# A six-stage transformer kernel: later slots for the state-space output, a head in pieces, experts' loads ahead

**Profiler page.** How to read it: one execution, slowest core, us unless ns; L and a number is a source line. 1 busy time by engine, 2 the same in 40 slices (tenths; PEclk the granted TensorE clock), 3 DMA queues, 4 the chain that set the end, 5 groups by cost and what they waited for, 6 DMA issues and landing times. The chain is left out here.

```text
span 3592.5 us, 60160 instructions
## 1 busy us (share of the span) xinstructions
PE 3001.2 (84%) x21562; PEld 2137.5 (59%) x21563; DVE 2317.3 (65%) x5340; ACT 1660.7 (46%) x3106; POOL 1140.9 (32%) x772
## 2 busy tenths in 40 slices
PE   3888888888868999477589999999979978986997
PEld 2656566666645776244355555555556756876886
DVE  3899898989873444599756666666234435653444
ACT  2666666666642333254314545554324435632332
POOL 1777877777860000000000000000010002234665
PEclk9888888898977999698769999999678988968999
DMA  3121212121102000100011111111021220034553
GB/s 122 48 95 48 94 47 94 47 85 56 64 36 72 15 15 10 46 1 1 23 21 20 20 20 20 20 20 20 1 66 30 51 51 17 1 152 152 183 178 136
DMA packets 59668, 197.30 MB, mean 55 GB/s; under 512 B 12559, under 2 KB 36879, under 8 KB 49463
## 3 DMA queue, kind: packets, MB, share of 16 engines
q1 hardware_dynamic: 54167, 179.91, 15.9%
q0 software_dynamic: 5280, 14.44, 1.1%
HBM read 153.46 MB, written 15.36 MB: 47 GB/s over the span
## 5 line engine op out<-in xcount | busy, mean ns | idle before, releaser
L354 POOL TENSOR_TENSOR mamba_u<-mamba_dtx,mamba_bc 128x1024 f32<-128x1024 f32 x256 | 598.2, 2357 | 128.3 <-PE mamba_ps_y L606 128.1
L439 ACT ACTIVATE mamba_ps_decay<-mamba_dt,mamba_a 128x256 f32<-128x256 f32 x1024 | 427.0, 464 | 182.5 <-DVE mamba_hc L516 130.3
L507 DVE TENSOR_TENSOR_SCAN mamba_ps_decay<-mamba_ps_decay,mamba_u 128x1024 f32<-128x1024 f32 x192 | 439.3, 2288 | 0.0
L1760 ACT ACTIVATE self_prob<-self_ps_t 128x1024 f32<-128x1024 f32 x256 | 255.4, 1022 | 215.8 <-DVE self_ps_t L1869 171.8
L1987 PE MATMUL self_ps_s<-self_qk 16*128 16x256 f32 x1968 | 302.8, 428 | 54.5 <-DVE self_top L1858 47.8
L2013 PE MATMUL self_ps_t<-self_qk 20*128 20x256 f32 x2048 | 314.1, 431 | 1.8 <-ACT self_prob L1760 1.8
L1858 DVE CUSTOM_DVE_ANT_0 self_sums<-self_ps_s,self_bias 128x256 f32<-128x256 f32 x492 | 179.3, 420 | 157.1 <-PE self_ps_s L1987 143.2
L1292 DVE TENSOR_REDUCE cross_top<-cross_ps_s 128x8 f32<-128x960 f32 x128 | 148.1, 1157 | 199.9 <-PE cross_ps_s L1423 199.9
L1698 POOL TENSOR_TENSOR self_ao<-self_part 128x512 f32<-128x512 f32 x16 | 20.4, 1275 | 800.7 <-DVE self_part L1886 800.7
L1987 PEld LDWEIGHTS self_ps_s<-self_qk 16*128 16x128 f32 x1968 | 180.8, 198 | 152.2 <-DVE self_top L1858 94.0
L606 PE MATMUL mamba_ps_y<-ident,mamba_hc 128*128 128x128 f32 x1536 | 201.9, 283 | 78.0 <-DVE mamba_hc L516 78.0
(11 more groups left out here) (423 smaller groups left out, 6405.8 us busy)
## 6 DMA issues: line engine op xcount, KB each, us to landing
mamba_bc<-mamba_rows SPq DMA_DIRECT2D x32, 2048.0 KB, 9.2
experts_w<-in_moe_w_dram SPq DMA_DIRECT2D x39, 1024.0 KB, 5.6
self_qk<-self_stage SPq DMA_DIRECT2D x128, 96.0 KB, 3.8
cross_q<-cross_q SPq DMA_DIRECT2D x32, 224.0 KB, 2.8
experts_got<-rows SPq DMA_DIRECT2D x39, 128.5 KB, 2.3
X<-in_x_dram SPq DMA_DIRECT2D x1, 4096.0 KB, 14.0
cross_q<-cross_topT SPq DMA_DIRECT2D x256, 2.0 KB
scratch<-X SPq DMA_DIRECT2D x16, 256.0 KB, 6.8
```

What stands on the lines that cost most here:

```text
L354: nc.gpsimd.tensor_tensor(u[:, g % NU, :, :], dtx[k][:, m:m + 1, :].broadcast_to([P, Q, N]), bc[k][:, Q * q:Q * (q + 1), :], ALU.mult).the ...
L439: ins = nc.scalar.activation(decay_of(g)[:, s, :], dt[k][:, m, :], ACT.Exp, scale=a[:, m, Q * q + s:Q * q + s + 1])
L507: nc.vector.tensor_tensor_scan(flat(h_of(g)), flat(decay_of(g)[:, :, :]), flat(u[:, g % NU, :, :]), 0.0, ALU.mult, ALU.add).then_inc(h_rea ...
L1760: nc.scalar.activation(prob[n % RING][:, 2 - 2 * e:4 - 2 * e, :, :].rearrange("p j a n -> p j (a n)"), ps_t[1 - e][:, :, :], ACT.Exp).then ...
```

**Starting point.**

| what | value |
|---|---|
| time, median of 3 | 3570.31 us (3567.51 to 3571.73) |
| profiled execution: time, span | 3594.25 us, 3592.5 us |
| PE, DVE, ACT, POOL busy, share of the span | 84%, 65%, 46%, 32% |
| one batch of the state-space stage, 548.46 to 609.94 us | 61.48 us |
| in it: PE, DVE, POOL, ACT busy | 52.53, 55.48, 48.79, 40.20 us |
| DVE's addition to X waits for PE's output projection (L530), 200 to 1150 us | 59.4 us in 15 waits, longest 10.8 |
| PE's second expert product (L2859) after "issue", 2990 to 3592 us | 12.3 us in 26 waits |

**Computes.**

```
x = x + state_space(_layernorm(x)); ...; x = x + experts_layer(_layernorm(x))

def state_space(hidden, ...):                  # _L0_attn_ref
    hn = (hidden - mu) / jnp.sqrt(var + 1e-05) * ln_w + ln_b
    x, gate = split(hn @ in_w.T + in_b)
    x = silu(causal_conv(x, conv_w) + conv_b)
    dt_raw, b_mat, c_mat = split(x @ xp_w.T)
    dt = softplus(dt_raw @ dtp_w.T + dtp_b)
    def step(state, ins):
        decay = jnp.exp(dt_t[..., None] * a)
        state = decay * state + (dt_t * x_t)[..., None] * b_t[:, None, :]
        y_t = jnp.einsum('bdn,bn->bd', state, c_t) + D * x_t
    ys = lax.scan(step, ...)
    return hidden + (ys * silu(gate)) @ out_w.T + out_b

def _moe(x, Wg, W1, b1, W2, b2):
    idx = jnp.argmax(x @ Wg.T, axis=-1)
    for e in range(8):
        out += (idx == e) * (relu(x @ W1[e] + b1[e]) @ W2[e] + b2[e])
```

**Patch.** In the state-space stage the output projection moves from slot 22 to 25 on PE, the addition to X from 23 to 27 on DVE, and the turns back of a batch from slots 8, 10, 13, 17 to 12, 13, 15, 17, with three buffers for the gated rows. X is loaded in four pieces inside this stage, the output weights last; the norm coefficients are made for the first 8 tiles, then, behind the constants, for the other 24. In the last stage the padding rows are written as soon as their places are known, the first two expert weights are fetched at the end of route, the semaphores are not cleared between route and moe, the rows are fetched four slots ahead, PE reads the expert's number before the first product, and PE's loop has four slots a round in place of two.

```diff
 def setup
-            sp.dma_start(X[:, :, :], A["x"].rearrange("(n p) d -> p n d", p=P)).then_inc(x_loaded, 16)
-            sp.wait_ge(x_loaded, 16)
 def mamba
-    T_GATED, T_BACK, T_TAKE = (4, 8, 12, 16), (8, 10, 13, 17), (9, 11, 14, 18)
-    T_OUT, T_ADD = G + 6, G + 7
+    T_GATED, T_BACK, T_TAKE = (4, 8, 12, 16), (12, 13, 15, 17), (13, 14, 16, 18)
+    T_OUT, T_ADD = G + 9, G + 11
+    FIRST, XC = 8, 4
...
-        ygT, yT = sb("ygT", [P, 2, TT, P]), sb("yT", [P, MC, N])
+        stats = hc[:, NH - 1, 0, 0:NT * 6].rearrange("p (t s) -> p t s", s=6)
+        ygT, yT = sb("ygT", [P, MC - 1, TT, P]), sb("yT", [P, MC, N])
...
+            load_x(0)
             for dst, name in loads:
                 sp.dma_start(whole(dst), A[f"mb_{name}"]).then_inc(loaded, 16)
+            for c in range(1, XC):
+                load_x(c)
+            sp.dma_start(whole(out_w), A["mb_out_w"]).then_inc(out_w_loaded, 16)
...
                 if g == F_COEF and not (type(i) is int and i == ITER - 1):
                     after(act, base_ready, i)
+                    act.wait_ge(coef_rest, 1)
...
-            layer_norm_stats(nc, ch, X, NT, stats, mv, pad)
-            inverse_root(nc, ch.link, mv, NT, veps, guess, tmp, r1)
...
+            dve.wait_ge(x_loaded[0], 16)
+            norm_of(0, FIRST)
+            nc.vector.tensor_copy(cf[0][:, :, :], coef[:, 0:TT, :]).then_inc(cf_ready, 1)
             dve.wait_ge(loaded, NLOAD)
...
             nc.vector.tensor_scalar(a[:, :, :], neg_a[:, :, :], -1.0, None, ALU.mult).then_inc(consts, 1)
-            nc.vector.memset(pad[:, :], 0.0).then_inc(cf_ready, 1)
+            for c in range(1, XC):
+                dve.wait_ge(x_loaded[c], 16)
+            norm_of(FIRST, NT)
+            nc.vector.memset(pad[:, :], 0.0).then_inc(coef_rest, 1)
...
                         dve.wait_ge(hc_summed, i * G + (m + 1) * QG)
-                        after(dve, yg_turned, i * MC + m - 1)
+                        after(dve, yg_turned, (i * MC, (i - 1) * MC + 2, (i - 1) * MC + 3, i * MC + 1)[m])
...
                 if t == T_OUT:
                     pe.wait_ge(y_ready, (i + 1) * MC)
+                    pe.wait_ge(out_w_loaded, 16)
 def route
-            sp.wait_ge(at_ready, 1)
+            sp.wait_ge(pads_known, 1)
             for e in range(E):
                 at = sp.value_load(pad_at[0:1, e:e + 1], min_val=0, max_val=E * REGION - P)
                 sp.dma_start(rows[bass.ds(at, P), :], padding[:, :]).then_inc(padded, 16)
+            sp.wait_ge(at_ready, 1)
+            for j in range(2):
+                e = sp.value_load(expert[0:1, j:j + 1], min_val=0, max_val=E - 1)
+                sp.dma_start(w1[j][:, :, :].rearrange("p (a c) f -> p a c f", a=1),
+                             A["moe_w1"][:, bass.ds(e, 1), :, :]).then_inc(w1_loaded[j], 16)
             sp.wait_ge(padded, 16 * (E + 2))
 def moe
+            for j in range(RING):
+                fetch(j)
+            for j in range(SLOTS - 2):
                 sp.wait_ge(h_ps, j * 2 + 2)
-                fetch_w1(j + 2, k)
+                fetch_w1(j + 2)
+                if j + RING < SLOTS:
+                    sp.wait_ge(y_turned, j + 1)
+                    sp.wait_ge(base_ready, j + 1)
+                    sp.wait_ge(token_ready, j + 1)
+                    fetch(j + RING)
...
-            def body(j, k, n):
-                up(j, k, n)
-                turn_y(j + 1, (k + 1) % 2, n + k)
-                down(j - 1, (k + 1) % 2)
+            def body(j, p, turned_slot, turned_count, w1_count):
+
+                e = expert_of(j - 1)
+                up(j, p, w1_count)
+                turn_y(j + 1, turned_slot, turned_count)
+                down(j - 1, 1 - p, e)
...
-            pairs(pe, body)
+            quads(pe, body)
 def program
                 route(...)
-                clear_semaphores(nc)
                 moe(...)
```

More of the change, by code:

```diff
@@ L137, in whole, with setup @@
     return t[tuple(slice(None) for _ in t.shape)]
-def setup(nc, A, X, ident, identb):
+def setup(nc, ident, identb):
     with Stage(nc, "setup") as st:
-        x_loaded, zeroed, made = st.sem("x_loaded"), st.sem("zeroed"), st.sem("made")
+        zeroed, made = st.sem("zeroed"), st.sem("made")
         block = st.block()
-        @block.sync
-        def _(sp):
-            sp.dma_start(X[:, :, :], A["x"].rearrange("(n p) d -> p n d", p=P)).then_inc(x_loaded, 16)
-            sp.wait_ge(x_loaded, 16)
         @block.gpsimd
@@ L242, in mamba @@
         pad, act_pad = sb("pad", [P, 1]), sb("act_pad", [P, 1])
-        stats, mv, mv2 = sb("stats", [P, NT, 6]), sb("mv", [P, NT, 2]), sb("mv2", [P, NT, 2])
+        mv, mv2 = sb("mv", [P, NT, 2]), sb("mv2", [P, NT, 2])
         veps, guess, tmp, r1, r2 = (sb(n, [P, NT]) for n in ("veps", "guess", "tmp", "r1", "r2"))
@@ L259, in mamba @@
         rows = [nc.dram_tensor(f"mamba_rows{k}", (2 * NS, N), F32).ap() for k in range(2)]
-        loaded, consts, a_exp = sem("loaded"), sem("consts"), sem("a_exp")
+        x_loaded, loaded, out_w_loaded = [sem(f"x_loaded{c}") for c in range(XC)], sem("loaded"), sem("out_w_loaded")
+        consts, a_exp, coef_rest = sem("consts"), sem("a_exp"), sem("coef_rest")
         astep, pstep, ystep = sem("act_step"), sem("dve_step"), sem("y_step")
@@ L276, in mamba @@
         loads = [(in_w, "in_w"), (conv_w, "conv_w"), (brow, "brow"), (one0, "one0"), (a_log, "A_log"), (ln_w, "ln_w"),
-                 (ln_b, "ln_b"), (in_b, "in_b"), (xp, "xp"), (dtp_w, "dtp_w"), (Dw, "D"),
-                 (out_w, "out_w")]
+                 (ln_b, "ln_b"), (in_b, "in_b"), (xp, "xp"), (dtp_w, "dtp_w"), (Dw, "D")]
         NLOAD = 16 * len(loads)
@@ L308, in _, with load_x @@
         def _(sp):
+            def load_x(c):
+                sp.dma_start(X[:, c * NT // XC:(c + 1) * NT // XC, :],
+                             A["x"][c * NT // XC * P:(c + 1) * NT // XC * P, :].rearrange("(n p) d -> p n d", p=P)
+                             ).then_inc(x_loaded[c], 16)
+            load_x(0)
             for dst, name in loads:
                 sp.dma_start(whole(dst), A[f"mb_{name}"]).then_inc(loaded, 16)
+            for c in range(1, XC):
+                load_x(c)
+            sp.dma_start(whole(out_w), A["mb_out_w"]).then_inc(out_w_loaded, 16)
             for i in range(ITER):
@@ L458, in _, with norm_of @@
             ch = Chain(dve, pstep)
-            layer_norm_stats(nc, ch, X, NT, stats, mv, pad)
-            inverse_root(nc, ch.link, mv, NT, veps, guess, tmp, r1)
[L461 to L470, removed]
+            def norm_of(lo, hi):
+                m, m2, v, g, w, ra, rb, co = (x[:, lo:hi] for x in (mv, mv2, veps, guess, tmp, r1, r2, coef))
+                n = hi - lo
+                layer_norm_stats(nc, ch, X[:, lo:hi, :], n, stats[:, lo:hi, :], m, pad)
+                inverse_root(nc, ch.link, m, n, v, g, w, ra)
+                ch.link(nc.vector.tensor_tensor(w, ra, ra, ALU.mult))
+                ch.link(nc.vector.tensor_tensor(m2[:, :, 1], m[:, :, 1], w, ALU.mult))
+                inverse_root(nc, ch.link, m2, n, v, g, w, rb)
+                ch.link(nc.vector.tensor_tensor(co[:, :, 0], ra, rb, ALU.mult))
+                ch.mark(nc.vector.scalar_tensor_tensor(out=co[:, :, 1], in0=m[:, :, 0], scalar=-1.0, in1=co[:, :, 0],
+                                                       op0=ALU.mult, op1=ALU.mult))
+                ch.mark(nc.vector.tensor_scalar(co[:, :, 2], ra, 1.0, None, ALU.add))
+                ch.link(nc.vector.scalar_tensor_tensor(out=co[:, :, 3], in0=m[:, :, 0], scalar=-1.0, in1=ra,
+                                                       op0=ALU.mult, op1=ALU.mult))
+            dve.wait_ge(x_loaded[0], 16)
+            norm_of(0, FIRST)
+            nc.vector.tensor_copy(cf[0][:, :, :], coef[:, 0:TT, :]).then_inc(cf_ready, 1)
             dve.wait_ge(loaded, NLOAD)
@@ L522, in tail @@
                         dve.wait_ge(hc_summed, i * G + (m + 1) * QG)
-                        after(dve, yg_turned, i * MC + m - 1)
+                        after(dve, yg_turned, (i * MC, (i - 1) * MC + 2, (i - 1) * MC + 3, i * MC + 1)[m])
                         g = gate[k][:, :, :].rearrange("p (r a) n -> p r (a n)", r=TT)[:, :, m * P:(m + 1) * P]
-                        nc.vector.tensor_tensor(ygT[:, m % 2, :, :], ps_y[:, :, :], g, ALU.mult).then_inc(yg_ready, 1)
+                        nc.vector.tensor_tensor(ygT[:, m % 3, :, :], ps_y[:, :, :], g, ALU.mult).then_inc(yg_ready, 1)
                 if t == T_ADD:
@@ L618, in turn_back @@
                 for r in range(TT):
-                    mm = nc.tensor.transpose(ps_out[:, m % 2, r * P:(r + 1) * P], ygT[:, m % 2, r, :], ident[:, :])
+                    mm = nc.tensor.transpose(ps_out[:, m % 2, r * P:(r + 1) * P], ygT[:, m % 3, r, :], ident[:, :])
                 mm.then_inc(yg_turned, 1)
@@ L2424, with route @@
 REGION = NT * P + P
-def route(nc, A, ident, YI, mv, scratch, rows, expert, row_at, w2, w2_loaded, small, small_loaded):
```

(64 more changed lines are left out.)

**After the run.** The kernel now needs 2.8% less time.

The changed kernel took 3471.41 us (median of 4 runs, 3470.66 to 3483.42) against 3571.02 us: a ratio of 0.9722, 95% interval 0.9691 to 0.9753, which is 99.6 us or 2.8% less. Cut at the same events in both kernels, the profiled spans lost their time in these stretches. The events are ACT's first normalisation, DVE's first statistics of the cross attention, POOL's first operation of route, and POOL's first scaling of an expert's output.

The account below looks back on a forecast made before the run. DVE was taken to set the state-space stage's pace, busy 55.48 of a 61.48 us batch. Savings of 48, 18, 8 and 8 us sum to 82 us, giving 3488 us, between 3460 and 3522.

Parts of the forecast that it names:

- the next scan can follow directly: State-space stage: with projection and addition four slots later, DVE's next scan finds its inputs ready, ending a 3.59 us wait.
- The term of 48 us for 14 batches: State-space stage: DVE's wait for the output projection goes, 3.4 us per batch, 48 us for 14 batches.
- The way to the other side: State-space stage: the projection delays POOL's u of group 12; 15 batches lose 78 us, about 3622 us; slower: 0.04.
- The head, 18 us: Head: coefficients for 8 tiles first let DVE start some 8 us earlier, the rest hidden under its wait; 18 us.
- Route to experts, 8 us: Between route and experts: earlier padding, weights in flight and no clearing of semaphores save about 8 us.
- The expert loop, 8 us: Expert loop: the earlier read of the expert's number and longer loop body save perhaps 8 us of PE's issue waits.
- the four-deep ring alone nothing: Expert loop: the four-deep ring for the rows would by itself save nothing.

Follow-up runs that it names:

- the last two: The changed kernel with rows fetched two slots ahead into the ring of four: read early 3494.92 us, read late 3498.37 us, one run each.

**Why the prediction was right, and where a step failed.**

The forecast was 82 us less (3488 us), the measurement 99.6 us less (3471.41 us, ratio 0.9722).

**Main cause.** More than half of the gain, 55 to 57 of 99.6 us, comes from moving the state-space stage's output projection three slots later in TensorE's queue, with the addition to X on VectorE behind it. With these late slots alone, put into the kernel before, the state-space stage took 981.8 us in place of 1039.1, 57 us less; with the projection and the addition alone put back into the changed kernel it took 1036.8 us. Before, TensorE came late out of the next batch's convolution, did the projection soon after, and VectorE, which sets the pace, stood 3.6 us in each batch in front of the addition. After, the projection stands behind the step-size product, the addition does not wait, and a batch takes 58.03 us in place of 61.48.

**The step "the next scan can follow directly".** The forecast held that, without the addition in its way, VectorE would find everything that its next scan needs. Right, and for the reason given: both inputs, POOL's product u and ScalarE's decay for group 8, were there, and the scan follows with no wait. Moving the addition alone would not have been enough: with the addition late and the projection in its old place, VectorE stood 3.00 us before the gating instead, behind sums that TensorE did after the projection, and the stage took 1036.5 us.

**The term of 48 us for 14 batches.** Right for the steady batches: 14 times 3.45 us is 48.3 us. That it came so near is in part luck, as two changes that the sum left out about cancel. VectorE's waits for ScalarE's decay went, 0.8 us per batch (9.3 us over 12.4 batches before), and its waits for POOL's u grew by 1.0 us per batch (12.0 us over 12.4 batches before, 25.9 over 13.1 after). The stage lost 55.3 us. Of the other 7 us, 4.6 us lie at its end, where nothing follows the last projection: VectorE waited 10.79 us for it before and 6.17 after. These are the windows of that projection, before and then after:

```profile
1064.00:1073.90 9.90, 9.79 (x20) 6.04 (x20) 0.00 (x0) 0.02 (x1) 0.00 (x0) 0.50 0.00 0
```

```profile
994.90:1000.10 5.20, 5.17 (x20) 3.46 (x20) 0.00 (x0) 0.00 (x0) 0.00 (x0) 1.00 0.00 0
```

The same 20 products ran at a granted clock of 0.50 before, which is the level of 1.2 GHz, and at 1.00 after, 2.4 GHz. Around its fall, between 1063.5 and 1064 us, TensorE had stood 2.37 us for the last group's rows and then 0.52 and 0.47 us around two transposes; in the changed kernel, where it did not fall, 1.19, 0.52 and 0.47 us. In all five kernels with the late slots the last wait is 6.17 us, in the two with the old order 10.79, and 9.21 where only the projection stands in its old place. The remaining 2.4 of the 7 us are not accounted for. The Trainium skill, "TensorE: Matmul & The Clock Gate", Part 1, says that the throttled clock is the default and that activity releases it; the granted clock in these windows agrees, with 0.50 after the longer pause. The forecast had no term for the clock.

**The way to the other side.** The forecast feared that the projection, now ahead of later sums on TensorE, would hold up POOL and so VectorE, and put that at 3622 us. It came only in small: POOL waited 1.76 us for those sums in one batch read from the profile, and a batch gained 3.45 us all the same. The 3622 us also took off 26 us for head and experts, where the forecast's own terms for them (18, 8 and 8) make 34.

**The head, 18 us.** Right: 18.4 us. Coefficients for 8 tiles free ScalarE at 22.29 us in place of 40.66, and those for the other 24 tiles end 5.10 us before VectorE is wanted.

**Route to experts, 8 us.** The forecast put this on earlier padding rows, weights already in flight and semaphores not cleared. The size is near, 6.1 us, but nearly all of it lies ahead of the first padding row, which is issued 5.8 us earlier in the stretch. The weights in flight took away TensorE's wait of 2.99 us for them, but the first rows came 4.95 us after their fetch in place of 2.04, and the first product no sooner after it. No run took these three parts singly.

**The expert loop, 8 us: the step that failed.** The forecast put it down to "the earlier read of the expert's number and the longer loop body", with "the four-deep ring alone nothing" (the ring holds the rows fetched four slots ahead). It is the other way round, so the right sign of this term was luck. The loop lost 14.5 us (309.66 to 295.19). With the read alone put back late it took 295.20 us. With the rows fetched two slots ahead as before and the read late, but the longer loop body kept, it took 309.84 us, the time of before, and TensorE's 12.6 us of "issue" waits ahead of the second product were back. So the new fetch order, rows four slots ahead and weights first, brought all of it; those two were not tried apart. Only with the old fetch order is the early read worth something: the loop took 304.69 us with it, 5.2 us less than without, and TensorE then waited 7.2 us for weights. Why the reader of the profile misses this: the waits bear the label "issue", not that of a transfer. In the kernel before:

```profile
3399.59 0.34 SPq L2699 DMA_DIRECT2D experts_got<-rows  x1
...
3400.70 0.34 SPq L2703 DMA_DIRECT2D experts_w<-in_moe_w_dram  x1
...
3402.32 0.38 PE L2834 MATMUL experts_ps_y<-ident,experts_got 128*128 128x128 f32 x2
...
3402.98 3.72 PE L2859 MATMUL experts_ps_z<-w,X 128*128 x16 [0.27 <-issue]
```

With a median of 2.3 us from issue to landing, the rows issued at 3399.59 us came at about 3401.9, for a transpose that began at 3402.32. The weights behind them, with 5.6 us, came at about 3406.3, just as their first load into TensorE began (3406.32). That TensorE's sequencer stood at the wait for these rows, and so came late to the read of the expert's number behind it, fits all four combinations: the new fetch order takes these waits away with either read (on PEld 0.8 and 0.9 us are left), and an early read takes most of them away with the old one (2.9 us of 19.6 are left). The Trainium skill, "Advanced Engine Details and Errata", section "Sequencer and Instruction Queues", tells that the sequencer queues engine instructions and executes control instructions itself; the runs agree in so far as the late read goes with 12.6 us of waits under the old fetch order and with none under the new, but no run shows the sequencer itself: how it got there is argued, not shown.

**The rest.** The touched stretches give 94.2 us of the 99.6. The other 5 us are not accounted for; they are less than the unchanged middle stages differ from one execution to the next.

**What to carry to other kernels.**

When the engine that sets the pace waits for another, look at what stands in that other engine's queue around the awaited work, and move the work to where the queue has room; moving only the wait lets the same idle time come back one instruction later (3.00 us for 3.6 here). A wait that the profile calls "issue" can be the shadow of a late transfer one step ahead in the same queue (here argued from four kernels): compare the landing of that transfer with the start of its user before blaming the instruction behind it.

**What the runs showed of the hardware that was not expected.**

The four middle stages, the same instructions in every kernel, took 2088.3 us in the profile of before, 2084.5 and 2074.0 with the old place of the projection, 2059.8 to 2060.8 in three kernels with the late slots, and 2074.3 and 2073.9 in the last two, which also have them. Nearly all of it lies in one stage, the self attention: 1192.5 us before and 1168.1 after, while the other three differ by 4 us together. In 80 us of that stage, from 720 us after its start, TensorE's granted clock was 0.62 before and 0.86 after. In one of the last two kernels, with the rows fetched two slots ahead and the read early, it was 0.59 there. The kernel before by itself took 3567.51 to 3594.25 us in five executions. So some 25 us of such a long kernel can come and go without a change of code, and a profile of one execution should be cut into stretches before its span is compared. Whether an earlier stage's order has a part in this was not settled.
